# TensorE's filler blocks in another order around an eight-graph LSTM, and a narrower wait at one of its steps

## The diff under test

`state_ready` of a later length now names the last split, of those already made by shorter lengths, that wrote one of the runs this step reads. For steps 4 and 6 to 13 this is the same number as before; for steps 3 and 5 it is 5 in place of 6, so step 2's split is no longer waited for by step 3 (step 5 stands behind step 4, which waits for it).

On TensorE the pieces are placed anew. The first normalised 16-block goes from behind step 1 to ahead of the period's transposes and step 0, and the three other normalised blocks move up by one or two steps. Steps 4 and 5 have nothing behind them; the first convolution's first 16-block and 8-block both stand behind step 6. The first half of the second `linear` goes from behind step 8 to behind step 9, and the first hidden product stands between its halves. The row sums of period 1 and the spread products of period 2 move up in the same way, and in period 8 the second normalised half goes from behind steps 5 and 7 to behind steps 6 and 7. Periods 1 and 2 no longer divide the 8-block at steps 8 and 9. On VectorE the first half's `source` of the second convolution moves with its product, from behind step 8's states to behind step 9's, and in period 1 the first half of the row sums is masked behind step 3 and no longer behind step 4.

```diff
     if k < N1:
         return k + 1
-    return N1 + sum(j < k and STEPS[j].p < STEPS[k].p for j in RESPLIT)
+    written = [j for j in RESPLIT if j < k and STEPS[j].p < STEPS[k].p and set(STEPS[j].runs) & set(STEPS[k].runs)]
+    return N1 + RESPLIT.index(written[-1]) + 1
...
-                    if front is not None and k == (8 if back is not None else 9):
+                    if front is not None and k == 9:
                         source(front, 1, 0)
-                    if front is not None and k == 9:
                         source(front, 1, 1)
...
-                    if k == 0 and front is not None:
-                        norm_transposed(front)
+                    if k == 0:
+
+                        if back is not None:
+                            normalised_hi(back, 0, ended)
+                        if second:
+                            row_sums(0, ALL_TILES)
+                        if third:
+                            spread_inverse_roots(0)
+                        if front is not None:
+                            norm_transposed(front)
...
                     if k == 1:
                         if back is not None:
-                            normalised_hi(back, 0, ended)
+                            normalised_lo(back, 0)
...
-                    if k == 2 and back is not None:
-                        normalised_lo(back, 0)
-                    if k == (3 if front is not None else 5) and back is not None:
+                    if k == 2 and third:
+                        spread_inverse_roots(1)
+                    if k in (2, 4) and second:
+                        row_sums(1, FIRST_TILES if k == 2 else LAST_TILES)
+                    if k == (2 if front is not None else 6) and back is not None:
                         normalised_hi(back, 1, ended)
-                    if k == (4 if front is not None else 7) and back is not None:
+                    if k == (3 if front is not None else 7) and back is not None:
                         normalised_lo(back, 1)
-                    if k == 5:
+                    if k == 6 and front is not None:
...
                     if k == 8 and front is not None:
-                        convolution_lo(front, 0, 1, ALL_TILES if back is not None else FIRST_TILES)
...
-                    if front is not None and k == (8 if back is not None else 9):
+                    if k == 9 and front is not None:
                         linear(front, 1, 0)
-                    if front is not None and k == 9:
+                        if back is not None:
+                            hidden(back, 0, front)
                         linear(front, 1, 1)
-                    if back is not None and front is not None and k == 9:
-                        for n in range(4):
-                            hidden(back, n, front)
+                        if back is not None:
+                            for n in range(1, 4):
+                                hidden(back, n, front)
```

More of the change, by code:

```diff
@@ L850, in stage @@
                         scaled_aggregate(back, 1)
-                    if k in (4, 6) and second:
-                        masked_row_sums(k // 2 - 2)
+                    if k in (3, 6) and second:
+                        masked_row_sums(k // 3 - 1)
                     if k == 6 and second:
@@ L1145, in stage @@
                             first_convolution_hi()
-                        elif front is not None:
+                        else:
                             convolution_hi(front, 0, 0)
-                    if k == 6 and front is not None:
                         convolution_lo(front, 0, 0)
@@ L1154, in stage @@
                     if k == 8 and front is not None:
-                        convolution_lo(front, 0, 1, ALL_TILES if back is not None else FIRST_TILES)
[L1156 to L1159, removed]
-                    if front is not None and k == (8 if back is not None else 9):
+                        convolution_lo(front, 0, 1)
+                    if k == 9 and start:
+                        pe.wait_ge(consts_in, 16 * (CONSTS - FIRST_CONSTS))
+                    if k == 9 and front is not None:
                         linear(front, 1, 0)
-                    if front is not None and k == 9:
+                        if back is not None:
+                            hidden(back, 0, front)
                         linear(front, 1, 1)
-                    if back is not None and front is not None and k == 9:
-                        for n in range(4):
-                            hidden(back, n, front)
-                    if back is not None and front is None and k in (8, 9):
+                        if back is not None:
+                            for n in range(1, 4):
+                                hidden(back, n, front)
+                    if k in (8, 9) and front is None and back is not None:
                         for n in range(2 * (k - 8), 2 * (k - 8) + 2):
```

## The program it belongs to

```python
h = jnp.maximum(_layernorm(x, axis=-1), 0.0)
x = x + _L0_gnn_ref(h, adj, ...)
h = jnp.maximum(_layernorm(x, axis=-1), 0.0)
x = x + _L1_gnn_ref(h, adj, ...)
```

```python
h = relu(einsum('ts,bsh->bth', adj, x @ Wg0 + bg0))
h = relu(einsum('ts,bsh->bth', adj, h @ Wg1 + bg1))
for p in range(1, MAX_SKIP + 1):
    nw = Tv // p
    wins = h[:, :nw * p, :].reshape(Bv * nw, p, Hd)
    last = _lstm_last(Wih[p - 1], Whh[p - 1], bih[p - 1], bhh[p - 1], wins)
    h = h.at[:, jnp.arange(nw) * p + (p - 1), :].set(last.reshape(Bv, nw, Hd))
```

## Where the time went without the edit

| | |
|---|---|
| median of 3 runs | 745.75 us (743.86 to 746.37) |
| the profiled execution | 744.84 us |
| its span in the trace | 743.0 us |
| TensorE busy | 672.2 us (90%) |
| VectorE busy | 523.4 us (70%) |
| ScalarE busy | 342.7 us (46%) |
| GpSimd busy | 80.4 us (11%) |

### Profiler output for the unedited kernel

The page is one execution under the profiler, slowest core; times in us unless marked ns, Lnnn a source line. Parts: engine busy times, 40 slices in busy tenths (PEclk is TensorE's granted clock), DMA queues, the critical chain, the costliest instruction groups (busy, mean ns, idle before and its releaser), DMA issues.

```text
span 743.0 us, 11668 instructions
## 1 busy us (share of the span) xinstructions
PE 672.2 (90%) x3796; PEld 578.4 (78%) x3796; DVE 523.4 (70%) x1256; ACT 342.7 (46%) x731; POOL 80.4 (11%) x64
## 2 busy tenths in 40 slices
PE   7988998899899989999899989998999988989975
PEld 6877887788887978888788888797888877877434
DVE  6885576677567667676767677766767467688675
ACT  5244445444444553354534544455335443632825
POOL 1020030023002200203002300221020002000000
PEclk9999999999999999999999999999999999999997
DMA  8810000000000100000000100010000000001408
GB/s 312 235 38 1 1 1 1 0 1 1 1 1 0 57 1 1 1 34 25 0 0 0 56 0 0 0 56 0 2 1 0 1 2 1 1 0 59 168 1 226
DMA packets 25562, 23.95 MB, mean 32 GB/s; under 512 B 2224, under 2 KB 19504, under 8 KB 25520
## 3 DMA queue, kind: packets, MB, share of 16 engines
q1 hardware_dynamic: 23360, 22.81, 9.4%
q10 hardware_dynamic: 2160, 0.61, 0.4%
HBM read 15.03 MB, written 8.39 MB: 32 GB/s over the span
## 4 chain that ended last, share of the span: by engine, by line
issue 56%; PE 22%; DVE 10%; POOL 5%; ACT 3%; DMA 1%; SPq 0%; POOLq 0%; DVEq 0%; ACTq 0%
PE bank L928 3%; PE bank L930 3%; PE bank L929 3%; PE bank L991 3%; PE bank L992 3%; PE bank L996 2%; POOL norm L348 2%; PE bank L956 2%; POOL rstd L409 2%; PE bank L984 1%; DMA xa<-adj_t_dram 1%; DVE cell L696 1%; DVE rec L707 1%; ACT cell_tanh L483 1%; ACT gate L478 1%
## 5 line engine op out<-in xcount | busy, mean ns | idle before, releaser
L478 ACT ACTIVATE gate<-bank,bias 128x258 f32<-128x258 f32 (+1 forms) x392 | 172.9, 505 | 270.8 <-PE bank L930 268.8
L928 PE MATMUL bank<-state_hi,wih_hi 128*128 128x258 f32 (+1 forms) x392 | 124.4, 317 | 35.6 <-DVE state_lo L605 33.9
L930 PE MATMUL bank<-state_hi,wih_lo 128*128 128x258 f32 (+1 forms) x392 | 119.5, 305 | 0.0
L929 PE MATMUL bank<-state_lo,wih_hi 128*128 128x258 f32 (+1 forms) x392 | 119.3, 304 | 0.0
L928 PEld LDWEIGHTS bank<-state_hi,wih_hi 128*128 128x128 f32 x392 | 75.6, 193 | 48.9 <-DVE state_lo L605 27.9
L991 PE MATMUL bank<-adj_hi,y_hi 128*128 128x512 f32 x256 | 101.9, 398 | 0.6 <-DVE y_hi L603 0.4
L992 PE MATMUL bank<-adj_lo,y_hi 128*128 128x512 f32 x256 | 101.3, 396 | 0.0
L707 DVE TENSOR_TENSOR rec<-gate,cell_tanh 128x258 f32<-128x258 f32 (+1 forms) x104 | 57.5, 553 | 56.9 <-ACT cell_tanh L483 56.9
L691 DVE TENSOR_TENSOR cand<-gate 128x258 f32<-128x258 f32 (+1 forms) x56 | 27.1, 483 | 73.5 <-ACT gate L478 73.4
L929 PEld LDWEIGHTS bank<-state_lo,wih_hi 128*128 128x128 f32 x392 | 75.8, 193 | 2.8 <-issue 0.2
L483 ACT ACTIVATE cell_tanh<-cell 128x258 f32<-128x258 f32 (+1 forms) x112 | 50.5, 451 | 56.2 <-DVE cell L696 47.1
(11 more groups left out here) (156 smaller groups left out, 1198.6 us busy)
## 6 DMA issues: line engine op xcount, KB each, us to landing
hidden_scratch<-hb SPq DMA_DIRECT2D x16, 256.0 KB, 2.0
hidden<-hidden_scratch SPq DMA_DIRECT2D x4, 1024.0 KB, 9.1
out_dram<-xa SPq DMA_DIRECT2D x16, 256.0 KB, 3.0
xa<-adj_t_dram SPq DMA_DIRECT2D x7, 512.0 KB, 8.9
xa<-x_dram SPq DMA_DIRECT2D x7, 512.0 KB, 7.3
xa<-x_dram SPq DMA_DIRECT2D x2, 256.0 KB, 3.7
h<-adj_t_dram SPq DMA_DIRECT2D x1, 512.0 KB, 11.2
whh_first_stage<-whh_t_dram SPq DMA_DIRECT2D x2, 256.0 KB, 11.4
```

The lines of the kernel that those rows point to most:

```text
L478: act.activation(gate[:, q, st.own], gate_ps[q][:, 0:n], ACT.Tanh if q == CELL else ACT.Sigmoid, bias=bias[:, (st.p - 1) * GATES + q:(st.p ...
L928: pe.matmul(bank, a_hi, b_hi, start=first, stop=False)
L929: pe.matmul(bank, a_hi, b_lo, start=False, stop=False)
L930: return pe.matmul(bank, a_lo, b_hi, start=False, stop=last)
```

## Measured

Change in run time: -3.1%.

| | before | after |
|---|---|---|
| median | 745.42 us (4 runs, 743.86 to 746.37) | 722.17 us (4 runs, 720.29 to 723.10) |
| ratio, with its 95% interval | | 0.9688 (0.9667 to 0.9709) |
| span of the profiled execution | 743.0 us | 721.3 us |
| its parts: ahead of period 1 | 42.6 | 44.7 |
| period 1 | 75.6 | 73.4 |

What follows compares the result with a forecast made beforehand. TensorE was taken as nearest to a bound, losing mostly in the first stretch to waits for VectorE's `state_lo`. Gains 14.0 + 1.9 + 2.4 + 4.9 = 23.2 us from 744.84 gave 721.6; forecast 722, own range 717 to 728.

Steps and rivals of the forecast that it cites:

- (a): Steady period's opening: the 16-block moved ahead of step 0 closes its 1.59 us stall and the 0.37 behind it.
- (b): Steady period, steps 1 and 2: no waits, and the residual sums are in time for the second 16-block.
- (c): Step 3's narrower wait: worth nothing in the steady period, something in periods 1, 2 and 8.
- (d): Steady period, steps 4 to 7: VectorE's queue of 22.3 us decides; step 7 cannot start before 386.6.
- (e): Steady period, TensorE before step 6's input: new 0.9 us stall for ScalarE's gate, then 1.1 us before step 7.
- Stretch two: Step 7 to next period's transposes: 1.0 us stall at third hidden product replaces 0.41; loss of 0.35 us.
- Period 1: Stall moves to step 4, falling from 2.79 to about 2.1 us; half clock costing 1.4 goes; gain 1.9.
- Period 2: Step 3 fills 1.1 us of a 3.02 stall, spread product 0.5, 24-block 1.2, less 0.4: gain 2.4.
- Period 8: 16-block covers 2.38 us before step 0; step 7 starts 4.1 us sooner, 0.8 for clock regained: gain 4.9.
- TensorE as the only bound: Rival 1, stretch one: TensorE's work alone, 32.7 us; a period falls by 4.7, total 714 us; chance 0.10.
- rival 3: LSTM chain, step 0 to 7, is the bound; decides if it shrinks under 2.25 us; 761 us; chance 0.04.
- VectorE's meetings with GpSimd: Rival 4, stretch two: one more such meeting every period, 1.25 us each; 729 us; chance 0.04.

Runs made afterwards that it cites:

- order_only: Kernel after with the old `state_ready` count, so only the new order remains: 726.79 us, ratio 0.9755 to the kernel before.
- aggregate_at_6: Kernel after with VectorE's second scaled aggregate moved from behind step 5 to behind step 6's states, only in periods with a front: 720.48 us, ratio 0.9655.
- linear_at_8: Kernel after with the first half of the second linear product and its source split back behind step 8: 719.93 us, ratio 0.9668.
- hidden_at_10: Kernel after with the third and fourth hidden products on TensorE moved from behind step 9 to behind step 10: 719.38 us, ratio 0.9646.
- moments_at_11: Kernel after with linear half behind step 8, second aggregate behind step 6, period 2 ones matmuls, and coming graph's moments behind step 11, not 10: 730.07 us.

## Review

### Why the prediction came out, point by point

- **(a), step 0.** Right. No wait, and the transposed states follow at once. Step 0 started 4.51 us after the opening; the forecast had 4.5.
- **(b), (c).** Right, with the residual sums ended 12.5 us after the opening (forecast 12.3). The wait's edit is worth nothing in the steady period, shown by `order_only`. That it is worth something in periods 1, 2 and 8 came true in 1 and 8 only.
- **(d), VectorE decides step 7.** The mechanism is right, and `aggregate_at_6` shows it. The sum was 22.3 us and measured 21.6: the two aggregates took 2.61 and 2.51 us where I had taken 2.75 each, step 5 3.04 where I had taken 3.29, and step 2 2.43 in place of 2.53. Step 6 with its hand-over took 3.26, as forecast.
- **(e), the new stall at step 6.** The place is right, the size was wrong: 0.9 forecast, 0.20 in the period shown and 0.41 in the one before. ScalarE began step 5's gates 0.5 us sooner, counted from the opening, than I had it. The idle time before steps 6 and 7 is 1.0 and not 2.0 us. The steady period is 0.5 us shorter than forecast by (d), less the 0.2 by which the residual sums were later; (e) adds nothing to that, since TensorE still waits for VectorE behind it.
- **Stretch two.** As forecast: a loss of 0.39 (forecast 0.35), a wait of 0.77 at the third hidden product (1.0). `linear_at_8` gives it back.
- **Period 1.** 2.1 us (forecast 1.9; its terms as written, 0.7 and 1.4 less 0.4, add to 1.7). The stall moved to step 4 as forecast, 1.70 us against 2.1, and the clock behind it stayed at 1.00. The wait's share is 2.3 us, since without it the clock falls too. The agreement is partly luck: in the executions with the half clock behind the opening wait, period 1 is 1.5 us longer and the gain is 0.6.
- **Period 2.** The step that failed. "Step 3 fills 1.1 us of the stall of 3.02, ... the 24-block covers step 7 (1.2)" is what happened, and it won 0.05. Filling the stall gave nothing: it became two, 1.92 and 1.66, the second for ScalarE's gate, which I had at nothing. Step 5 starts only 0.3 us sooner after the opening than before. And the cover of step 7 was eaten by the clock, which stayed at half through nearly all of step 5; with the clock held, step 0 to step 7 takes 2.2 us less. I had priced the half clock where the change removed it, in periods 1 and 8, and not where it could stay or lengthen.
- **Period 8.** 5.5 us against 4.9. From 580 to 582 us the clock is 1.00, where before it was 0.50 behind step 0's start. Step 7 starts 26.8 us after the opening, before 31.9, with no wait.
- **The other rivals.** TensorE as the only bound did not come: step 7 still waits. The chain from step 0 to step 7 shrank from 35.2 to 29.6 us, far over the 2.25 from which rival 3 decides. VectorE's meetings with GpSimd did not change in the kernel after (1.77, 0.88 and 1.88 us, as before); one of them grew by 0.27 us as soon as TensorE got ahead, in `hidden_at_10`.

What stays open: why the clock differs between executions where the work does not. At the opening of period 1 that is 1.5 us between kernels with the same order. No run was made for it. Nor does a run tell whether the first wait of period 2 alone would have cost as much, or why it stayed down longer there than in the kernel before.

### What to carry to other kernels

Before a filler is moved to close a stall, ask what it covered where it stood. One block moved to the right place made this kernel 7.9 us slower, and 22.2 us faster once a wait that was too wide let the next block take over its old duty. And put a price on the clock at every wait that remains, not only at those that go: behind waits of under 2 us the half clock ate all that period 2 had gained, and matmuls of no use in them won it back. Such a price is a chance and not a sum, as the same wait was followed by the half clock in one execution and not in the next.

### What the runs showed of the hardware that I had not expected

TensorE's clock can fall behind a wait of under 2 us, and the same wait does not always bring it down. Behind the 1.8 us that open period 1 in the new order it was 0.50 in four executions and 1.00 in five; in `moments_at_11` it was 0.56 behind a wait of 1.94 and 1.00 behind one of 1.93 in the next period; in period 2 of the kernel after it had fallen before the second wait, which follows the 1.92 by nine matmuls, was over. In the steady periods of the kernels before and after, with single waits of 0.8 to 1.6 us, it stayed at 1.00. The Trainium skill (TensorE: Matmul & The Clock Gate, Part 1) says that the gate goes by how busy the engine has been of late; period 2 agrees, 1.00 with the waits filled and 0.53 without.

A cast with a single input met GpSimd's product just as products of two inputs did: `rec_hi` took 1.87 us in place of 0.29, in the kernel before already. The Trainium skill (SBUF — State Buffer, Who interferes with whom) has casts among the operations that can hold the shared port pair; the trace agrees.
